# A two-layer decoder on one core: inputs laid out turned by the host, gains folded into weights, a shorter coupled network, attention weights turned as half tiles

## What was changed

The host also hands over x and the context with tokens last (xT, ctxT), and seven weights of layer 0 transposed; the kernel's own turning of them goes. The normalised copies h and z0 are no longer made before their projections: the gain is multiplied into the weights once, in the first pass, the column means are taken out of them, the offset goes into the bias, and the factor 1/sigma of a token is applied to the product. In the coupled network the first layer's product with the twisted input is made once; later cycles combine the two products on VectorE. The final state is put together from coefficients of a token on x and its twisted copy. The attention weights are turned as 64-row halves into two banks.

```diff
 def turn0(it, u):
     pe.wait_ge(n0_done.sem, n0_done.at(it, u + 1))
+    if u > 0:
+        pe.wait_ge(t0_kept_v.sem, t0_kept_v.at(it, u))
+        pe.wait_ge(t0_kept_a.sem, t0_kept_a.at(it, u))
     for hh in range(2):
-        read = (t0_kept_v, t0_kept_a)[hh]
-        if u > 0:
-            pe.wait_ge(read.sem, read.at(it, u))
         for tt in range(TS):
             for st in range(TS):
-                mm = pe.transpose(bank(4 + hh)[:, tt * S + st * P:tt * S + (st + 1) * P],
-                                  e0[:, u % 2, st, hh, tt * P:(tt + 1) * P], ident[:, :])
-        mm.then_inc(t0_done.sem, 1)
+                for g in range(2):
+                    rows, place = slice(64 * g, 64 * (g + 1)), 64 * ((hh * TS + tt) * TS + st)
+                    mm = pe.transpose(bank(4 + g)[:, place:place + 64],
+                                      e0[rows, u % 2, st, hh, tt * P:(tt + 1) * P], ident[rows, rows])
+    mm.then_inc(t0_done.sem, 1)
 ...
 def turn_x(it, n):
     for h in range(HC):
-        mm = pe.transpose(bank(4 + h // 4)[0:M, (h % 4) * P:(h % 4 + 1) * P], ex[:, n % 2, h, :], ident[:, :])
+        for g in range(2):
+            rows = slice(64 * g, 64 * (g + 1))
+            mm = pe.transpose(bank(4 + g)[0:M, h * 64:(h + 1) * 64], ex[rows, n % 2, h, :], ident[rows, rows])
 ...
+def load_turned_x(sp, it):
+    for b in range(NB):
+        sp.dma_start(turned_x[:, :, b * S:(b + 1) * S], I["xT"][it * NB + b].rearrange("(k p) s -> p k s", p=P)
+                     ).then_inc(xt_in.sem, 16)
-def turn_input(it, b): ...
-def turn_context(it): ...
-def turn_cross_weights(): ...
-def turn_ffn_weights(): ...
 ...
+def fold_norms():
+    pe.wait_ge(got["attn1"].sem, 16 * (4 + 2 * KD))
+    pe.wait_ge(got["x1"].sem, 16 * 2)
+    pe.wait_ge(wide_ready.sem, wide_ready.at(0, 2))
+    pe.wait_ge(hid_done.sem, hid_done.at(0, T))
+    for weight, width, gain, offset, n in FOLDED:
+        for k in range(KD):
+            mm = pe.matmul(bank(n)[:, 0:width], norm_wide[offset][:, k, :], weight[:, k, :], start=(k == 0), stop=(k == KD - 1))
+        mm.then_inc(fold_done.sem, 1)
+    for i, (weight, width, gain, offset, n) in enumerate(FOLDED):
+        pe.wait_ge(fold_scaled.sem, fold_scaled.at(0, i + 1))
+        for k in range(KD):
+            mm = pe.matmul(bank(n)[:, D:D + width], ones, weight[:, k, :], start=(k == 0), stop=(k == KD - 1))
+        mm.then_inc(fold_meaned.sem, 1)
 ...
+def turn_sum3(it, b):
+    pe.wait_ge(summed["3"].sem, summed["3"].at(it, b + 1))
+    turn(it, "h", res, b)
 ...
 def out_1(it, b):
-    pe.wait_ge(kept["z0"].sem, kept["z0"].at(it, b + 1))
-    project_batch(it, turned_a, c_w["Wo"], KD, b, OUT_1[b]).then_inc(y5_done.sem, 1)
+    pe.wait_ge(o1_kept.sem, o1_kept.at(it, KD * (b + 1)))
+    project_batch(it, o1, c_w["Wo"], KD, b, OUT_1[b]).then_inc(y5_done.sem, 1)
 ...
 weigh_1(it, 2 * GX - 1)
 turn_back(it, 1)
-if then is not None:
-    keys0(then, 3)
-turn_normed(it, "z0", aff, 1)
-if then is not None:
-    keys0(then, 4)
 out_1(it, 1)
 if then is not None:
-    keys0(then, 5)
+    for j in (3, 4, 5):
+        keys0(then, j)
 ...
+def net_1_twisted(it, b):
+    for c in range(KD):
+        for k in range(KD):
+            weight = n_w1[:, 0, c * P:(c + 1) * P] if k == 0 else n_w1m[:, c * P:(c + 1) * P]
+            mm = pe.matmul(bank(TWISTED[b])[:, c * S:(c + 1) * S], weight,
+                           turned_a[:, 1 - k, b * S:(b + 1) * S], start=(k == 0), stop=(k == KD - 1))
+    mm.then_inc(hh1x_done.sem, 1)
 ...
 for b, r in step:
     if r == 0:
-        pe.wait_ge(x5_signed.sem, x5_signed.at(it, b + 1))
+        pe.wait_ge(normed["5"].sem, normed["5"].at(it, b + 1))
         turn(it, "c0", xs["5"], b)
-    net_1(it, r, b)
-    if r == 0:
+        net_1(it, b)
         global_net_1(it, b, then)
+        net_1_twisted(it, b)
 ...
 def couple(it, r, b):
-    dve.tensor_tensor(twist[:, b, :, :], old[:, :, h], cpl[:, b, :].unsqueeze(1).to_broadcast([P, KD, S]),
-                      ALU.mult).then_inc(twist_done.sem, 1)
-    dve.tensor_tensor(new[:, 0, h], old[:, 0, h], twist[:, b, 1, :], ALU.add)
-    dve.tensor_tensor(new[:, 1, h], old[:, 1, h], twist[:, b, 0, :], ALU.subtract).then_inc(st_done.sem, 1)
+    if r == 0:
+        dve.tensor_tensor(z_part[:, b, :, :], crossed, by, ALU.mult).then_inc(z_scaled.sem, 1)
+        dve.tensor_tensor(z_now[:, b, :, :], plain, z_part[:, b, :, :], ALU.add).then_inc(z_ready.sem, 1)
+        dve.tensor_tensor(z_part[:, b, :, :], plain, by, ALU.mult).then_inc(z_scaled.sem, 1)
+        dve.tensor_tensor(z_twisted[:, b, :, :], crossed, z_part[:, b, :, :], ALU.subtract).then_inc(z_freed.sem, 1)
+    else:
+        dve.tensor_tensor(z_part[:, b, :, :], z_twisted[:, b, :, :], by, ALU.mult).then_inc(z_scaled.sem, 1)
+        dve.tensor_tensor(z_now[:, b, :, :], z_now[:, b, :, :], z_part[:, b, :, :], ALU.add).then_inc(z_ready.sem, 1)
```

More of the change, by code:

```diff
@@ L276, in decoder @@
         aff = gated
+        norm_wide = {n: view(x1_room, 256 * i, P, [KD, P]) for i, n in enumerate(("L1_attn_ln1_b", "L1_xattn_beta0"))}
+        FOLDED = ((m_w["Wv"], D, "L1_attn_ln1_g", "L1_attn_ln1_b", 0), (m_w["Wo"], D, "L1_attn_ln1_g", "L1_attn_ln1_b", 1),
+                  (c_w["Wo"], D, "L1_xattn_g0", "L1_xattn_beta0", 4), (wfi, 2, "L1_attn_ln1_g", "L1_attn_ln1_b", 5))
         z1g = xs["z1"]
-        state = (view(work, E, P, [KD, N]), view(x2_room, 0, P, [KD, N]))
+        z_now, z_twisted = view(work, E, P, [NB, KD, S]), view(work, E + 3072, P, [NB, KD, S])
+        z_part = view(x1_room, 0, P, [NB, KD, S])
+        x5_twisted = view(x2_room, 0, P, [T, D])
         h1 = view(work, E + 1024, P, [KD, N])
@@ L283, in decoder @@
         tf = view(xh_room, 0, P, [NB, S])
-        cpl = view(xh_room, N, P, [NB, S])
-        twist = view(x1_room, 0, P, [NB, KD, S])
+        cpl = (view(xh_room, N, P, [NB, S]), view(work, R + 256, P, [NB, S]))
+        mixed = view(work, R + 768, P, [NB, S])
+        coef, cross_coef, out_coef = sb("coef", [P, T, 3]), sb("cross_coef", [P, T, 2]), sb("out_coef", [P, T, 2])
+        n_w1m = sb("n_w1m", [P, D])
+        sign = sb("sign", [P, 1])
         n_w4_wide = sb("n_w4_wide", [G3, P])
@@ L291, in decoder @@
         base = sb("base", [P, NB])
[L293 to L300, removed]
+        wn = {"gate": view(late, 0, P, [KD, F0]), "up": view(late, 2048, P, [KD, F0]), "down": view(late, 4096, P, [C0, D])}
+        x_in, xt_in = signal("x_in", 16), signal("xt_in", 16 * NB)
+        ctx_in_s = signal("ctx_in", 16 * NB)
         got = {n: signal("got_" + n) for n in ("v0", "qk0", "o0", "x0", "ffn0", "ctx", "attn1", "x1", "ffn1",
@@ L401, in decoder @@
         x4b_done, z1g_done = signal("x4b_done"), signal("z1g_done", NB)
-        x5_signed = signal("x5_signed", NB)
+        folded = signal("folded")
+        wide_ready, fold_scaled = signals_at("fold_pool", ("wide", "scaled"), 6, {"wide": (0, 1), "scaled": (2, 1)}).values()
+        fold_done, fold_meaned = signals_at("fold_pe", ("done", "meaned"), 8, {"done": (0, 1), "meaned": (4, 1)}).values()
+        x5_twist_done = signal("x5_twist_done", NB)
         CB = CYCLES * NB
[L405 to L408, removed]
+        hh1_done, hh1x_done = signal("hh1_done", NB), signal("hh1x_done", NB)
+        hh1_kept, hh2_done, hh2_kept, hh3_done, hh3_kept = (
+            signal(n, CB) for n in ("hh1_kept", "hh2_done", "hh2_kept", "hh3_done", "hh3_kept"))
+        tf_done, tf_tanh, cpl_done = (signal(n, CB) for n in ("tf_done", "tf_tanh", "cpl_done"))
+        z_scaled, z_ready = signal("z_scaled", CB), signal("z_ready", CB - NB)
+        z_freed = signal("z_freed", NB)
+        mix_product, mix_plain, mix_ready = signal_rounds("mix_steps", ("product", "plain", "ready"), NB)
+        coef_kept, coef_crossed, coef_ready, x5_scaled = signal_rounds("coef_steps", ("kept", "crossed", "ready", "x5 scaled"), NB)
         final_turned = signal("final_turned", NB)
@@ L412, in decoder, with half_of @@
         base_done = signal("base_done", NB)
-        N_CONST = 14
+        N_CONST = 13
         N_ZEROED = 1
-        N_SMALL = 7
+        N_SMALL = 10
         N_COLS, N_ROWS = 3, 2
         blk = es.enter_context(nc.Block())
+        def half_of(tile, g):
+            return tile.rearrange("p h t (s e i) -> p (h t s) e i", e=2, i=64)[:, :, g, :]
         def by_tile(w, k):
@@ L1214, in one_pass @@
                 coupled_ffn(it, then)
+            project_first()
             pe.wait_ge(const_ready.sem, N_CONST)
             pe.wait_ge(zeroed.sem, N_ZEROED)
-            for b in range(NB):
-                turn_input(0, b)
-            project_first()
             scores0(0, 0)
@@ L1297, in keep_e0t @@
             def keep_e0t(it, u):
-                act.wait_ge(t0_done.sem, t0_done.at(it, 2 * u + 2))
-                act.copy(e0t[:, u % 2, 1, :, :].rearrange("p a b -> p (a b)"), bank(5)).then_inc(t0_kept_a.sem, 1)
+                act.wait_ge(t0_done.sem, t0_done.at(it, u + 1))
```

(73 more changed lines are left out.)

268 lines of the change are left out of this document (105 added, 163 removed).

## The computation

```python
x = ln(x + L0_attn(x))           # 16 heads of 64: softmax(q k^T / (64*64*16)) v, then WO
x = ln(x + L0_xattn(x, ctx))     # 16 heads of 16; (q @ Wq.T + bq), ..., out @ Wo.T + bo
x = ln(x + L0_ffn(x))            # ternary weights, 8-bit activations: down(silu(gate(x)) * up(x))
x = ln(x + L1_attn(x))           # h = ln1(x)*g + b; v = h@Wv+bv; log gates h@Wf+bf, h@Wi+bi
                                 # o = sigmoid(h@Wo+bo); decay attention; x += o*attn; then an MLP
x = ln(x + L1_xattn(x, ctx))     # out = Q + A V; out = ln(out)*g0+beta0
                                 # out = out + relu(out @ Wo + bo); ln(out)*g1+beta1
x = ln(x + L1_ffn(x))

def L1_ffn(x):                   # the coupled network
    gf = global_net(x.mean(axis=1))
    out = x
    for _ in range(3):
        tf = sigmoid(gelu(gelu(gelu(out @ w1 + b1) @ w2 + b2) @ w3 + b3) @ w4 + b4)   # one number a token
        coupling = 0.1 + adaptive_range * (0.7 * gf + 0.3 * tf - 0.5) * 2.0
        o_r, o_i, p_r, p_i = split(out, 4)
        out = out + coupling * concat([p_r, -p_i, -o_r, o_i])
    return out
```

## Baseline

| what | us |
|---|---|
| time, median of 3 runs | 1333.83 (1331.92 to 1334.95) |
| profiled execution, its span | 1333.1 |
| TensorE busy | 1151.1 |
| TensorE weight load busy | 746.3 |
| VectorE busy | 760.2 |
| ScalarE busy | 665.9 |
| GpSimd busy | 298.3 |

### Its profile

One profiled execution on the slowest core, in us unless ns is written; L12 is line 12 of the kernel. 1 busy time (PEld: TensorE's weight loads), 2 busy tenths in 40 slices (PEclk: granted clock), 3 DMA queues, 4 the chain that ended last, 5 costly groups with the idle time before them and its releaser, 6 DMA issues.

```text
span 1333.1 us, 18120 instructions
## 1 busy us (share of the span) xinstructions
PE 1151.1 (86%) x6482; PEld 746.3 (56%) x6482; DVE 760.2 (57%) x1807; ACT 665.9 (50%) x1774; POOL 298.3 (22%) x603
## 2 busy tenths in 40 slices
PE   6987998899889998898879999899988997688975
PEld 2454654674556654674455664576455664476543
DVE  0176278556546468565646647754655637864554
ACT  1465255357346545537446724545634735544632
POOL 1145201130105420221004520212011541023010
PEclk9999999997889999998699999999688999999578
DMA  9300400000000000000000000000000000000000
GB/s 243 112 9 1 144 1 1 1 0 1 17 0 25 1 16 1 0 1 1 17 0 24 1 16 1 1 1 1 1 1 0 17 1 1 1 0 1 1 1 16
DMA packets 29989, 22.68 MB, mean 17 GB/s; under 512 B 14476, under 2 KB 29260, under 8 KB 29772
## 3 DMA queue, kind: packets, MB, share of 16 engines
q1 hardware_dynamic: 29308, 19.93, 5.6%
q10 hardware_dynamic: 592, 1.59, 0.3%
HBM read 19.42 MB, written 2.10 MB: 16 GB/s over the span
## 4 chain that ended last, share of the span: by engine, by line
PE 68%; DVE 14%; ACT 10%; issue 4%; POOL 3%; DMA 1%; SPq 0%; POOLq 0%; DVEq 0%
PE PS L526 8%; PE PS L513 7%; PE PS L930 5%; PE PS L654 4%; PE PS L670 4%; PE PS L701 4%; PE PS L687 4%; PE PS L602 3%; ACT work L1487 3%; PE PS L943 3%; PE PS L585 2%; PE PS L795 2%; PE PS L904 2%; PE PS L574 2%; POOL work L2141 2%
## 5 line engine op out<-in xcount | busy, mean ns | idle before, releaser
L2127 POOL TENSOR_TENSOR rstd<-var,minus_half 128x2 f32<-128x2 f32 x64 | 45.9, 717 | 632.8 <-DVE var L1609 632.8
L1487 ACT ACTIVATE work<-PS,nmax 120x256 f32<-120x256 f32 x256 | 117.9, 490 | 60.8 <-DVE nmax L2017 60.8
L1680 DVE TENSOR_REDUCE nmax<-PS 128x2 f32<-128x512 f32 x128 | 82.1, 683 | 86.8 <-PE PS L654 86.8
L2017 DVE TENSOR_REDUCE nmax<-PS 120x2 f32<-120x512 f32 x128 | 82.0, 684 | 83.5 <-PE PS L930 83.5
L2141 POOL TENSOR_SCALAR work<-work,inv 128x256 f32<-128x256 f32 x256 | 125.6, 509 | 0.0
L1293 ACT ACTIVATE work<-PS,nmax 128x256 f32<-128x256 f32 x256 | 118.1, 482 | 1.2 <-DVE nmax L1680 1.1
L2122 POOL TENSOR_TENSOR pool_pause<-minus_half 128x1 f32<-128x1 f32 x96 | 30.1, 314 | 285.4 <-DVE inv L1687 166.4
L930 PE MATMUL PS<-x_room 32*120 32x256 f32 x512 | 81.1, 495 | 12.4 <-ACT work L1487 8.7
L670 PE MATMUL PS<-ident,work 128*128 128x128 f32 x512 | 70.8, 282 | 14.6 <-POOL work L2141 14.2
L687 PE MATMUL PS<-work 128*64 128x256 f32 x512 | 71.6, 401 | 8.8 <-ACT work L1299 5.4
L670 PEld LDWEIGHTS PS<-ident,work 128*128 128x128 f32 x512 | 56.0, 142 | 39.3 <-POOL work L2141 25.9
(11 more groups left out here) (266 smaller groups left out, 2463.7 us busy)
## 6 DMA issues: line engine op xcount, KB each, us to landing
x_room<-in_x_dram SPq DMA_DIRECT2D x4, 512.0 KB, 4.2
xa<-in_x_dram SPq DMA_DIRECT2D x4, 512.0 KB, 4.0
out_dram<-x_room SPq DMA_DIRECT2D x4, 512.0 KB, 2.9
rows<-in_rows_dram ACTq DMA_DIRECT2D x1, 1536.0 KB, 8.6
late<-in_L_attn_W_dram SPq DMA_DIRECT2D x2, 768.0 KB, 7.1
wv<-in_L_attn_kernel_dram SPq DMA_DIRECT2D x2, 512.0 KB, 8.9
wq<-in_L_attn_kernel_dram SPq DMA_DIRECT2D x2, 512.0 KB, 9.4
wk<-in_L_attn_kernel_dram SPq DMA_DIRECT2D x2, 512.0 KB, 7.7
```

Source lines behind the costliest of these rows:

```text
L1487: op = act.activation(e1[:, par, r, kv, :], bank(SCORE_1[r])[0:M, kv * S:(kv + 1) * S], ACT.Exp, bias=nmax1[:, par, r, kv:kv + 1], accum_o ...
L1680: dve.tensor_reduce(nmax0[:, u % 2, hh, :], bank(2 * (u % 2) + hh).rearrange("p (t s) -> p t s", t=TS), AX.X, ALU.max, negate=True).then_i ...
```

## On the chip

The kernel now needs 3.2% less time.

The changed kernel takes 1291.61 us (median of four runs, 1286.67 to 1296.04), against 1334.39 us before in the same set; the ratio is 0.9679, with a 95% interval of 0.9657 to 0.9701: 42.8 us less.

What follows compares the result with a forecast made beforehand. TensorE was taken to bound the kernel nearly everywhere, with a chain through TensorE, ScalarE and VectorE in the coupled network. Terms of 0, -13, -10, -6, -3 and -6 summed to minus 38, some 4 given back: 1300 us, between 1278 and 1328.

Steps and rivals of the forecast that it cites:

- Half tiles worth zero: Turning attention weights by half tiles: eight pairs cost what eight whole tiles cost, about 1.0 us, so it counts zero.
- Coupled network, minus 13 us: Coupled network: no first-layer product in cycles two and three, crossed product puts back 1.0 us; minus 13 us in four passes.
- The 4.3 us that were to leave the chain: Coupled network: time per pass leaving the chain without the later cycles' first-layer product, VectorE still making the new state.
- End of the last cross attention, minus 10 us by reordering the keys: Keys move behind the output projection, so the turn no longer waits for normalised copy and key product: 2 to 3 us a pass.
- Turns of inputs and context, minus 6 us: Turns of the inputs and context go from TensorE: about 1.7 us a pass, minus 6 us.
- Earlier turn ahead of the gates, minus 3 us: The turn before the gates comes earlier: minus 3 us.
- First pass, minus 14 us for the weights no longer turned and plus 8 for folding the gains: First pass: feed-forward and cross weights' turns go, about 14 us; folding gains, a serial four-engine chain, returns about 8: minus 6.
- 4 us given back to a lower clock: Some 4 us of the summed gain lost to a lower clock where TensorE idles more.

## Review

### Why the prediction was right or wrong

The forecast was 1300 us within 1278 to 1328, and 1291.6 us was measured, 42.8 us less than before. The total held, in part by luck: of its terms several missed, and they made up for each other.

The main cause: work was taken off TensorE, above all in the first attention, and the clock gave back more on top. In the first attention the profiled executions lost 29.6 us: with the attention weights turned as whole tiles again this stage got 14.0 us back over the four passes, and with whole tiles it was still 14.9 us shorter in the first pass, where the weights are no longer turned (up to 2.9 of it by the clock). Another part, 17.0 us in the last cross attention, came with TensorE's clock: its half-clock time in passes one to three fell from 75.9 to 31.0 us, up to 22 us at half speed. That the clock can move this stage so far with its instructions unchanged is shown: with 2.2 us of spare products ahead of it it took 53.0 instead of 46.9 us. Which share of the 17.0 us belongs to the removed copy and which to the moment of arrival stays open.

Point by point:

- Half tiles worth zero: wrong, the step that failed. The forecast took a pair of 64-row loads to cost what one 128-row load costs, because loads in the two halves overlap. They do overlap, but the pair was cheaper: sixteen half-tile loads cover 0.58 us of a group, 73 ns a pair, against 109 ns for a whole tile's load (56.0 us for 512), and the next step starts 0.55 us after the turn began instead of 1.02 us. Whether the loads or the shorter products set that step no run tells apart. With whole tiles put back the first attention took 14.0 us more. The cross attention behind it took 2.7 us more in passes one to three and 3.2 us less in the last, where the halves leave TensorE waiting for VectorE's copy. The kernel took 7.8 us more.
- Coupled network, minus 13 us: too large. At equal half-clock time it is 3.2 us a pass shorter than the old one, and the crossed product puts 1.1 to 1.2 us back ahead of it in passes one to three (1.0 forecast): about 2 us a pass where 3.3 were forecast. In the profiled executions before and after even that doesn't show: the network got 5.4 us shorter and the steps from the turn ahead of it to its second layer 7.1 us longer, with 27 us at half clock in the network before and 46 after. With the old network put back alone the kernel took 1295.5 us, not clearly another time. The 4.3 us that were to leave the chain were mis-sized: TensorE now waits 2.85 and 2.14 us for ScalarE, which by the new code waits for VectorE's state.
- End of the last cross attention, minus 10 us by reordering the keys: too large, and most of the gain lies elsewhere. Behind the second turning back the turn came 0.9 to 1.4 us earlier in passes one to three, where 2 to 3 were forecast, and the crossed product took it back. The larger gain lies ahead of the second turning back. With the normalised copy put back the kernel took 9.0 us more, and in the profiled execution that earlier stretch alone grew by 10.9 us.
- Turns of inputs and context, minus 6 us: not found. With whole tiles in both kernels, passes two and three of the first attention differ by 0.0 and 1.6 us, and 3.1 us at half clock before, none after, make up for the 1.6. TensorE waits more there instead (5.98 us idle against 4.77 in pass two).
- Earlier turn ahead of the gates, minus 3 us: too small. The stretch from the gates to the decay products lost 8.1 us. In pass two TensorE waits 0.4 us less ahead of each of the two sequences' gates, and 3.3 us at half clock went. With the copy normalised first again the kernel took 20.6 us more, but 11.7 us of that came up in the last cross attention, so the 20.6 us are not this part's own price.
- First pass, minus 14 us for the weights no longer turned and plus 8 for folding the gains: both held (14.9 and 8.5 us).
- 4 us given back to a lower clock: not found. In the profiled executions mean clocks of 0.922 before and 0.926 after are 208 and 190 us at half clock, less and not more. But the changed kernel's two slower runs, at 0.918, had 212 us, so even the sign changes from run to run.

### What to carry to other kernels

Where transposes stand in TensorE's stream one after the other, try them as two row halves into two banks, and copy out after both; measure the stream from step to step, not the load by itself, and look where nothing fills the wait for the copies: there the halves lost 3.2 us. Put one-time weight preparation where no engine has running work queued behind it: the fold of four weights cost 8.5 us in the first pass, with VectorE's sum 7.3 us behind its start; with one weight that sum came 4.3 us behind it. When undoing a part moves a stage that it doesn't touch, compare the granted clock of that stage first, and delay that stage by a little spare work, to see how far the clock alone moves it, before the difference is put down to the part.

### What the runs showed of the hardware

Whole runs of one and the same kernel differ with the clock: the changed kernel's four runs had spans of 1285.1 and 1284.3 us at mean clocks of 0.926 and 0.927, and 1292.7 and 1292.9 us at 0.918. A difference of 8 us between single runs of two variants is thus no more than one variant does by itself.

More work made a stage faster: with 8.7 us of spare products put into the last pass's last cross attention its granted clock was 0.85 instead of 0.60, and it was 5.6 us shorter. The engine waited less there, 7.3 us against 8.7. Yet the same waits ahead of the same instructions were followed by a fall of the clock in one kernel and by none in another, so the waits of a stage alone don't foretell it.

Loads in the two row halves stack up: sixteen half-tile loads of 141 ns each, 2.26 us together, cover 0.58 us. The Trainium skill, page "TensorE: Matmul & The Clock Gate", section "The mechanism" of its part on packing small matmuls, lists that a weight load overlaps running products only where the row group differs; its text above that list also lets a load for the background weight buffer be pulled ahead of them. The half tiles agree with the first. The whole tiles, which use all rows, don't fit it: eight loads cover 0.86 us and eight products 1.09 us, and the next step starts 1.02 us after the first, so here too loads ran beside products. That fits the second, though no run here shows the buffer.

The halves go to two banks, and the copies of both wait for the whole group; the product with the values now waits 18.9 us in all, nearly all for VectorE's copy, where its counterpart before waited 8.8 us. The Trainium skill, page "TensorEngine Tiling (Array Packing)", section "Gotcha 1: PSUM Pressure", says that row tiles write to different banks and can't use one bank at the same time. No run here tried one bank.
